# A gated cross-attention block: the first batch's loads, turned tiles and last weighing in another order

## The chip, the core and the metric

The kernel runs on one NeuronCore of a Trainium2 chip. The core has a matrix engine (TensorE, PE in the profile; its weight loads are PEld), a vector engine (VectorE, DVE), an activation engine (ScalarE, ACT), GpSimd (POOL), and SyncE (SP), which here only issues transfers. Each engine takes its own queue in order; between engines there are semaphores only. Transfers are issued from the queues of SyncE and ScalarE and run on 16 DMA engines. The metric is device time in microseconds (us) of one execution, lower is better.

## The reference, cut to what matters

```python
x = x + tanh(g_xattn) * xattn(layernorm(x), ctx, ctx, mask, Wq, bq, Wk, bk, Wv, bv, Wo, bo)
x = x + tanh(g_ffn) * ffn(layernorm(x), w_gate, w_up, w_down)

# xattn: 16 heads of 32; x is (8, 512, 512), ctx is (8, 77, 512)
q, k, v = query @ Wq + bq, key @ Wk + bk, value @ Wv + bv
probs = softmax(where(mask == 0, -1e9, q @ k.T / sqrt(32)))
attn = (probs @ v) @ Wo + bo
# ffn: 512 -> 1536 -> 512, weights are integers / 127
h = silu(x @ wg.T) * (x @ wu.T)
out = h @ wd.T
```

All is float32. There are eight batches of 512 rows.

## The kernel before

Products run in float16 with each operand split in a high and a low part (three products for one), so every operand is first scaled, copied to a high part (ScalarE) and a low part (VectorE or GpSimd). A batch goes through four chunks of four heads. In each chunk VectorE masks the scores, ScalarE takes exponentials, VectorE inverts their sums, GpSimd multiplies by them, ScalarE and VectorE make the high and low parts of the probabilities (`p16`), and a DMA transpose (a "turned tile" below) brings a tile of 128 rows into `pt16`. TensorE then weighs the values with the turned probabilities into `aux` (`weigh_values`), and ScalarE and VectorE split the result (`high_attn`, `low_attn`) for the output projection (`project`).

The order of the work is written out by hand. There is a long opening, then `first_batch`, which runs on all engines in some 20 steps `n`, with lists of steps that say what belongs to which (`WEIGH_STEP`, `V_STEP`, `SPLIT_STEPS`, `CLEAR_STEPS`), and then a loop in which the attention of batch b is interleaved with the feed-forward products of batch b - 1. In the opening and the first batch, all weights are loaded, their largest element is found (`largest`), made the same on all partitions by a product on TensorE (`across`), turned into a scale, and the weights are split. Keys of all batches are made in two halves of four batches (`keys`, `copy_keys`, `high_keys`, `low_keys`); the first batch's key blocks are copied within on-chip memory to `k_blocks` (semaphore `k_first`). Values are made one batch at a time in a pair of buffers (`copy_values`, `high_values`, `low_values`, `store_values`).

Names in the rows: `wu_lo<-in_wk` and `wd_lo<-in_ctx_t` are the loads of wk and of the context into room that later holds other weights; `wd_hi<-in_wv` is wv; `pt<-in_wq` is wq; `stage_a<-in_wg_t`, `stage_b<-in_wu_t`, `stage_a<-in_wd_t` are the gate, up and down weights; `xt<-xn` are the turned tiles of normalised x; `pt<-p` are turned probabilities.

What the change touches stands around these places. SP's opening issues x, wq, the biases, wk, two halves of context, and small things, then the four turned tiles of x, then wv, then the key blocks. ScalarE issues the gate load behind the split of wq (L852) and the up load behind the fourth query copy (L864). `k_stage` (the keys before their split) lies in the room of the gate's low part, so that part can be cleared only in step 4. In the first batch `turned_probs` gives one buffer for all chunks, so a chunk's tiles are turned only when the chunk before has been weighed. The last chunk is weighed whole, then projected.

## Time and profile before

| | us |
|---|---|
| median of 3 runs | 869.46 |
| lowest, highest | 868.38, 870.91 |
| the profiled execution's own time | 867.9 |
| its span, first to last instruction | 866.1 |
| TensorE busy in the span | 787.1 (91%) |
| VectorE, ScalarE, GpSimd busy | 584.7, 504.8, 328.1 |
| mean granted clock of TensorE (1 is full) | 0.968 |

The profile is that of one execution. Busy time is the time in which an engine had an instruction under way. A row of the timeline merges neighbouring instructions of one line and shape; in brackets it has the idle time of the engine before them and what ended it. A transfer's time runs from its issue to its landing.

### The profile page before, as it was taken

To read this page: it belongs to the slowest core of one execution; us is meant where nothing else is said; L and a number is where in the kernel's file an instruction comes from. 1 tells how busy PE (TensorE), PEld (TensorE's weight loads), DVE (VectorE), ACT (ScalarE), POOL (GpSimd) and SP (SyncE) were. 2 spreads that over 40 slices of the span, in tenths; PEclk is the share of its full clock that TensorE was granted. 3 is DMA by queue.
4 is the path that set the end of the run, shared out by engine and by line. 5 is a ranking of instruction groups with operands and counts; after the bars stand their busy time and mean duration, and the time that the engine had idled before them with its cause. 6 is when DMAs were issued, how large, how long until landed. Compare 5 with 4: busy or idle time off the path is not lost.

```text
span 866.1 us, 14425 instructions
## 1 busy us (share of the span) xinstructions
PE 787.1 (91%) x4244; PEld 351.0 (41%) x4244; DVE 584.7 (68%) x1174; ACT 504.8 (58%) x1542; POOL 328.1 (38%) x363
## 2 busy tenths in 40 slices
PE   3766723999999999999999999999999999999998
PEld 2332200444444444444444444444444444434443
DVE  6548683668677768677777767676777587855431
ACT  3237783499428952797169814993389428951330
POOL 2007354244353444255225442444335342552230
PEclk9889875999999999999999999999999999999999
DMA  8675757424663456344743475246533653553001
GB/s 301 166 249 155 207 114 147 95 63 74 135 144 83 77 113 156 96 93 86 175 108 64 93 169 135 48 89 149 128 82 73 135 138 89 91 110 73 12 1 49
DMA packets 236950, 98.89 MB, mean 114 GB/s; under 512 B 213896, under 2 KB 219640, under 8 KB 236792
## 3 DMA queue, kind: packets, MB, share of 16 engines
q1 hardware_dynamic: 231912, 83.63, 43.3%
q10 hardware_dynamic: 5008, 14.89, 5.2%
q8 instruction: 15, 0.25, 0.1%
q14 instruction: 15, 0.12, 0.0%
HBM read 36.46 MB, written 11.54 MB: 55 GB/s over the span
## 4 chain that ended last, share of the span: by engine, by line
PE 53%; ACT 20%; DVE 10%; issue 6%; DMA 6%; SPq 2%; POOL 1%; DVEq 1%; ACTq 1%; POOLq 0%
PE big L1318 31%; PE big L1500 19%; ACT prob L694 11%; ACT stage_b L720 3%; DMA stage_b<-p 2%; DVE stage_b L1089 2%; ACT p L704 2%; DVE stage_b L1098 2%; PE aux L1426 1%; SPq L406 1%; DVE prob L1061 1%; DMA k_blocks<-wu_hi 1%; ACT stage_a L727 1%; PE big L1346 1%; DMA pt<-in_wq 1%
## 5 line engine op out<-in xcount | busy, mean ns | idle before, releaser
L578 POOL TENSOR_TENSOR stage_a<-stage_b,stage_a 128x512 f16<-128x512 f32 x96 | 111.1, 1157 | 289.3 <-ACT stage_a L727 289.3
L694 ACT ACTIVATE prob<-prob,nmax 128x77 f32<-128x77 f32 x512 | 176.0, 348 | 17.6 <-DVE nmax L1068 17.6
L1318 PE MATMUL big<-xt,wg_hi 128*128 128x512 f16 x768 | 182.0, 380 | 0.0
L1318 PE MATMUL big<-xt,wu_hi 128*128 128x512 f16 x768 | 181.6, 379 | 0.0
L1500 PE MATMUL big<-wd_hi,stage_a 128*128 128x512 f16 x768 | 169.8, 379 | 0.3 <-POOL stage_a L578 0.3
L1089 DVE SCALAR_TENSOR_TENSOR stage_b<-stage_b,big 128x512 f32<-128x512 f32 x96 | 65.7, 684 | 94.1 <-ACT stage_b L720 91.5
L566 POOL TENSOR_TENSOR prob<-prob,rsums 128x308 f32<-128x308 f32 x128 | 94.2, 753 | 76.7 <-DVE rsums L1073 76.7
L1318 PEld LDWEIGHTS big<-xt,wu_hi 128*128 128x128 f16 x768 | 74.0, 98 | 93.3 <-issue 6.0
L1500 PEld LDWEIGHTS big<-wd_hi,stage_a 128*128 128x128 f16 x768 | 73.6, 98 | 94.2 <-issue 5.5
L1318 PEld LDWEIGHTS big<-xt,wg_hi 128*128 128x128 f16 x768 | 70.6, 98 | 84.7
L676 ACT ACTIVATE xn<-xa 128x512 f16<-128x512 f32 x60 | 35.1, 623 | 118.2 <-DVE xa L1016 98.6
L704 ACT ACTIVATE p<-prob 128x616 f16<-128x616 f32 x128 | 90.7, 713 | 19.1 <-POOL prob L566 16.0
L694 ACT ACTIVATION_READ_ACCUMULATOR prob<-prob,nmax 128x1 f32 x512 | 97.2, 190 | 0.0
L727 ACT ACTIVATE stage_a<-stage_b 128x512 f16<-128x512 f32 x96 | 60.0, 625 | 43.4 <-DVE stage_b L1098 43.2
L1318 PE MATMUL big<-xt,wq_hi 128*128 128x512 f16 x256 | 77.8, 386 | 6.4 <-DMA xt<-xn 6.4
L1098 DVE SCALAR_TENSOR_TENSOR stage_b<-stage_b,h_unscale,big 128x512 f32<-128x512 f32 x96 | 71.5, 745 | 10.7 <-PE big L1318 3.9
L720 ACT ACTIVATE stage_b<-big,tanh_scale 128x512 f32<-128x512 f32 x96 | 64.6, 673 | 17.4 <-PE big L1318 17.4
L1061 DVE SCALAR_TENSOR_TENSOR prob<-sc,score_scale,cap 128x308 f32<-128x308 f32 x128 | 62.5, 529 | 10.3 <-PE sc L1408 10.3
L589 POOL TENSOR_TENSOR x<-x,stage_b 128x512 f32<-128x512 f32 x28 | 41.4, 1484 | 71.6 <-DMA x<-in_x 71.6
L1077 DVE SCALAR_TENSOR_TENSOR p<-prob,p 128x308 f16<-128x308 f32 x128 | 61.2, 484 | 2.0 <-ACT p L704 2.0
L714 ACT ACTIVATE qa_hi<-aux 128x512 f16<-128x512 f32 x32 | 18.7, 585 | 63.6 <-PE aux L1426 63.6
L1068 DVE TENSOR_REDUCE nmax<-prob 128x8 f32<-128x616 f32 x64 | 50.9, 795 | 2.2
(134 smaller groups left out, 963.9 us busy)
## 6 DMA issues: line engine op xcount, KB each, us to landing
xa<-in_x SPq DMA_DIRECT2D x9, 1024.0 KB, 5.3
out<-x SPq DMA_DIRECT2D x28, 256.0 KB, 2.2
stage_a<-in_wg_t ACTq DMA_DIRECT2D x1, 3072.0 KB, 12.5
stage_b<-in_wu_t ACTq DMA_DIRECT2D x1, 3072.0 KB, 11.0
stage_a<-in_wd_t ACTq DMA_DIRECT2D x1, 3072.0 KB, 12.8
x<-in_x SPq DMA_DIRECT2D x12, 256.0 KB, 2.7
x<-in_x ACTq DMA_DIRECT2D x12, 256.0 KB, 2.7
wd_lo<-in_ctx_t SPq DMA_DIRECT2D x2, 616.0 KB, 10.9
```

The costliest lines, as they stand in the source:

```text
L566: pool.tensor_tensor(p3, p3, rsums[:, c % 2, t, :].unsqueeze(2).to_broadcast((P, HPC, CT)), ALU.mult).then_inc(prob_done, 1)
L578: pool.tensor_tensor(h_lo[:, m, :], hf[:, m % 2, :], h_hi[:, m, :], ALU.subtract).then_inc(h_lo_done, 1)
L694: ins = act.activation(cols, cols, ACT.Exp, bias=nmax[:, c % 2, t, j:j + 1], accum_out=psums[:, c % 2, t, j:j + 1])
L704: act.activation(high, p3.unsqueeze(2).to_broadcast((P, HPC, 2, CT)), ACT.Identity, scale=P_TOP).then_inc(p_hi_done, 1)
L720: act.activation(th[:, m % 2, :], gate_bank[m][:, :], ACT.Tanh, scale=tanh_scale[:, 0:1]).then_inc(tanh_done, 1)
L727: act.activation(h_hi[:, m, :], hf[:, m % 2, :], ACT.Identity).then_inc(h_hi_done, 1)
L1061: ins = dve.scalar_tensor_tensor(prob[:, c % 2, t, :].rearrange("p (h s) -> p h s", h=HPC), score_tile(t), score_scale[:, 0:1], cap_f[:, t ...
L1077: dve.scalar_tensor_tensor(p16[:, t, :, CT:2 * CT], prob[:, c % 2, t, :].rearrange("p (h s) -> p h s", h=HPC), P_TOP, p16[:, t, :, 0:CT], ...
L1089: dve.scalar_tensor_tensor(gt[:, m % 2, :], th[:, m % 2, :], 1.0, gate_bank[m][:, :], ALU.add, ALU.mult).then_inc(gt_done, 1)
L1098: dve.scalar_tensor_tensor(hf[:, m % 2, :], gt[:, m % 2, :], h_unscale[:, 0:1], up_bank[m][:, :], ALU.mult, ALU.mult).then_inc(hf_done, 1)
L1318: mm = pe.matmul(bank, lhs, rhs, start=(n == 0), stop=(n == len(pairs) - 1))
L1500: mm = pe.matmul(bank[:, :], lhs, rhs, start=(m == 0 and n == 0), stop=(m == MH - 1 and n == len(pairs) - 1))
```

## The change

- SP's opening: wk and the first half of the context come ahead of wq and the biases. TensorE makes three of the first four key products, then the maximum over partitions for wk, wq and bq, then the fourth.
- ScalarE copies two of the first keys ahead of the split of wq and two behind it; the gate load is issued behind these. The first keys are split after one query copy and no longer after two.
- SP waits for `k_first` before the load of x of batch 1, ScalarE before the up load. The load of wo is issued in step 3, after the low part of all keys.
- `k_stage` lies in `prob` and `x1`; the gate's low part is cleared by GpSimd in the opening.
- In the first batch, chunk 2 is turned into the second buffer, `pt16_too` (in the room of the up load), so chunk 3 waits for the weighing of chunk 1 and no longer for that of chunk 2. High and low part of the weighed values, and of the values, come one step later; the stores of values move by one step too.
- The last chunk of the first batch is weighed in two halves of 256 rows with a tile of the projection between them. The residual load moves from ScalarE to SP, behind the last turned tile.

```diff
-WQ, QB, WK, CX, KB, WV, WG, WU, WD, WO, VB = range(11)
+WK, WQ, QB, CX, KB, WV, WG, WU, WD, WO, VB = range(11)
...
-CLEAR_STEPS = {2: [(1, 0)], 3: [(1, 1)], 4: [(0, 0), (0, 1)], 17: [(2, 0)], 18: [(2, 1)]}
+CLEAR_STEPS = {2: [(1, 0)], 3: [(1, 1)], 17: [(2, 0)], 18: [(2, 1)]}
...
-        k_stage = early(wg_lo, (KD, B * CT))
...
+        k_stage = [t.rearrange("p k n -> p (k n)")[:, 0:KD * HALF * CT].rearrange("p (k n) -> p k n", k=KD)
+                   for t in (prob[:, 0], x1[:, :, :])]
...
-            return pt16_too if c % 2 and not (isinstance(b, int) and b == 0) else pt16
+            if isinstance(b, int) and b == 0:
+                return pt16_too if c == 2 else pt16
+            return pt16_too if c % 2 else pt16
...
                         sp.wait_ge(q_lo_done, KD)
+                    elif t == 0 and c == 1:
+                        sp.wait_ge(pv_done, 1)
+                    elif t == 0 and c == 2:
+                        sp.wait_ge(w_hi_done, HI_ORDER.index(WU) + 1)
+                        sp.wait_ge(w_lo_done, HI_ORDER.index(WU) + 1)
                     elif t == 0:
-
-                        sp.wait_ge(pv_done, c)
+                        sp.wait_ge(pv_done, 2)
                     turn_tile(0, c, t)
+                    if n - 3 in V_STEP:
+                        store_values(V_STEP.index(n - 3))
+                    if n == 4:
+                        load_values(0)
                     if n == 3:
-                        store_values(0)
-                        store_values(1)
-                        load_values(0)
-                    elif n - 2 in V_STEP:
-                        store_values(V_STEP.index(n - 2))
+
+                        sp.wait_ge(k_lo_done, 2)
+                        sp.dma_start(x1[:, :, :], wo.rearrange("(k p) n -> p k n", p=P)).then_inc(wo_loaded, 16)
...
+                sp.wait_ge(w_hi_done, HI_ORDER.index(WO) + 1)
+                sp.wait_ge(w_lo_done, HI_ORDER.index(WO) + 1)
+                sp.dma_start(x1[:, :, :], x_v[0]).then_inc(first_res_loaded, 16)
                 turn_layernorm(0, 1)
...
-            sp.dma_start(x1[:, :, :], wo.rearrange("(k p) n -> p k n", p=P)).then_inc(wo_loaded, 16)
+            sp.wait_ge(k_first, 16 * HPC)
             load_x(1)
...
-                    if n - 1 in V_STEP:
-                        low_values(V_STEP.index(n - 1))
+                    if n - 2 in V_STEP:
+                        low_values(V_STEP.index(n - 2))
...
             layernorm_scale1(0)
+            clear(0, 0)
+            clear(0, 1)
             first_batch()
...
-                    if n - 1 in WEIGH_STEP:
-                        high_attn(0, WEIGH_STEP.index(n - 1))
-                    if n - 1 in V_STEP:
-                        high_values(V_STEP.index(n - 1))
+                    if n - 2 in WEIGH_STEP[:KD - 1]:
+                        high_attn(0, WEIGH_STEP.index(n - 2))
+                    if n == 18:
+                        high_layernorm(0, 1)
+                    if n in (19, 20):
+                        high_attn_half(n - 19)
+                    if n - 2 in V_STEP:
+                        high_values(V_STEP.index(n - 2))
...
+            act.wait_ge(bias_loaded, 32)
+            copy_keys(0, 0)
+            copy_keys(1, 0)
             split_weights(WQ, wq_hi[:, :, :], pt_sb[:, :, :])
+            copy_keys(2, 0)
+            copy_keys(3, 0)
+
             act.dma_start(stage_a[:, :].rearrange("p (k n) -> p k n", k=KD),
                           wg_t.rearrange("(k p) n -> p k n", p=P)).then_inc(wg_loaded, 16)
...
+            act.wait_ge(k_first, 16 * HPC)
             act.dma_start(stage_b[:, :].rearrange("p (k n) -> p k n", k=KD),
                           wu_t.rearrange("(k p) n -> p k n", p=P)).then_inc(wu_loaded, 16)
...
+            def first_projection():
+
+                weigh_half(0)
+                pe.wait_ge(v_copied, B)
+                pe.wait_ge(k_copied, 2 * KD)
+                pe.wait_ge(w_lo_done, HI_ORDER.index(WO) + 1)
+                pe.wait_ge(half_lo_done, 1)
+                project(0, (0,))
+                weigh_half(1)
+                project(0, (1,))
+                pe.wait_ge(attn_lo_done, KD)
+                project(0, (2, 3))
...
-            across(GROUP_OF[WQ])
             pe.wait_ge(wk_loaded, 16)
             for c in range(KD):
+                if c == KD - 1:
+                    across(GROUP_OF[WQ])
                 keys(c, 0)
```

The new functions `weigh_half`, `high_attn_half` and `low_attn_half` do for 256 columns of `aux` what `weigh_values`, `high_attn` and `low_attn` do for 512; the first half has semaphores of its own.

Where the instructions stand, at three places. First ScalarE's opening: `xn` is the split x, `wg_lo` the copied keys in the kernel before, `pt` and `qa_hi` queries. Before:

```order
L676 ACTIVATE xn<-xa 128x512 x4
L662 ACTIVATE wq_hi<-pt,wscale 128x2048
L852 DMA stage_a<-in_wg_t 128x4x1536
L733 ACTIVATE wg_lo<-big,bk_sb 128x308 x3
L733 ACTIVATE wg_lo<-aux,bk_sb 128x308
```

And now, where `prob` takes the copied keys:

```order
L692 ACTIVATE xn<-xa 128x512 x4
L755 ACTIVATE prob<-big,bk_sb 128x308 x2
L678 ACTIVATE wq_hi<-pt,wscale 128x2048
L755 ACTIVATE prob<-big,bk_sb 128x308
L755 ACTIVATE prob<-aux,bk_sb 128x308
L878 DMA stage_a<-in_wg_t 128x4x1536
```

The gate load moved behind the fourth copy of keys, and two copies moved ahead of the split of wq.

Second, SP's first turned probabilities and value stores (`v_rows<-xt`). Before:

```order
L426 DMA_TRANSPOSE pt<-p 128x8x128
L385 DMA v_rows<-xt 77x2x512
L387 DMA v_rows<-xt 77x512
L385 DMA v_rows<-xt 77x2x512
L387 DMA v_rows<-xt 77x512
L394 DMA v<-v_rows 128x512
L396 DMA v<-v_rows 96x512
L396 DMA v<-v_rows 7x512
L426 DMA_TRANSPOSE pt<-p 128x8x128 x2
L385 DMA v_rows<-xt 77x2x512
L387 DMA v_rows<-xt 77x512
```

And now:

```order
L432 DMA_TRANSPOSE pt<-p 128x8x128
L391 DMA v_rows<-xt 77x2x512
L393 DMA v_rows<-xt 77x512
L465 DMA x<-in_wo 128x4x512
L432 DMA_TRANSPOSE pt<-p 128x8x128
L391 DMA v_rows<-xt 77x2x512
L393 DMA v_rows<-xt 77x512
L400 DMA v<-v_rows 128x512
L402 DMA v<-v_rows 96x512
L402 DMA v<-v_rows 7x512
L432 DMA_TRANSPOSE pt<-p 128x8x128 x2
L391 DMA v_rows<-xt 77x2x512
```

The store of values 1 now stands behind the wo load and the second tile, and the store of values 2 behind the fourth tile and no longer behind the third.

Third, SP's last turned tiles ahead of the loop. Before:

```order
L426 DMA_TRANSPOSE pt<-p 128x8x128
L385 DMA v_rows<-xt 77x2x512
L387 DMA v_rows<-xt 77x512
L426 DMA_TRANSPOSE pt<-p 128x8x128 x5
L406 DMA_TRANSPOSE xt<-xn 128x8x128 x8
```

And now:

```order
L432 DMA_TRANSPOSE stage_b<-p 128x8x128 x2
L391 DMA v_rows<-xt 77x2x512
L393 DMA v_rows<-xt 77x512
L432 DMA_TRANSPOSE pt<-p 128x8x128 x4
L476 DMA x<-in_x 128x4x512
L412 DMA_TRANSPOSE xt<-xn 128x8x128 x8
```

Chunk 2 now goes to the second buffer (`stage_b<-p`), chunk 3 to the first (`pt<-p`), and the residual load stands between the last turned probabilities and the turned x.

## Rows read from the trace of the kernel before

**Rows 1.** Busy by stretch: length, PE, PEld, DVE, ACT, POOL (count), clock, DMA, GB/s
```profile
31.40:56.43 25.03, 17.74 (x73) 9.22 (x74) 11.39 (x24) 8.80 (x12) 0.00 (x0) 0.84 0.53 188
56.43:136.06 79.63, 45.91 (x208) 18.56 (x208) 61.05 (x127) 59.90 (x177) 39.88 (x35) 0.82 0.58 159
136.06:146.47 10.41, 1.05 (x8) 0.17 (x9) 3.65 (x7) 1.38 (x2) 5.05 (x4) 0.50 1.17 217
146.47:170.48 24.01, 24.01 (x109) 10.37 (x109) 12.84 (x28) 9.01 (x13) 5.52 (x9) 0.89 0.38 63
170.48:866.10 695.62, 686.39 (x3814) 304.35 (x3812) 476.11 (x951) 418.19 (x1330) 273.16 (x304) 1.00 0.45 99
```

**Rows 2.** Timeline of TensorE, keys and first query product: start, length, line, tiles, idle
```profile
14.19 8.73 PE L1318 MATMUL big<-wd_lo,wu_lo 128*128 128x308 f32 x24 [0.95 <-DMA wd_lo<-in_ctx_t]
22.75 2.24 PE L1318 MATMUL aux<-wd_lo,wu_lo 128*128 128x308 f32 x8
...
31.40 1.01 PE L1318 MATMUL big<-xt,wq_hi 128*128 128x512 f16 x2 [6.41 <-DMA xt<-xn]
```

**Rows 3.** Timeline of TensorE, the first scores
```profile
56.43 0.44 PE L1408 MATMUL sc<-k_blocks,qa_hi 64*128 64x154 f16 x4 [7.29 <-DMA k_blocks<-wu_hi]
```

**Rows 4.** The chain that ended last, 0 to 60 us: start, length, what
```profile
1.27 8.26 DMA pt<-in_wq
...
46.01 10.28 DMA k_blocks<-wu_hi
```

**Rows 5.** Waits of VectorE, 57 to 136.1 us: us in total, times, longest
```profile
DVE prob L1061 <- PE sc L1408: 10.3, 2, 8.5
DVE qa_lo L1083 <- ACT qa_hi L714: 8.8, 3, 4.1
...
DVE xt L1050 <- PE big L1346: 1.5, 2, 0.9
```

**Rows 6.** The chain that ended last, 130 to 171 us: start, length, what
```profile
138.79 4.97 DMA pt<-p
...
144.00 1.07 PE aux L1426 x8
...
146.47 23.57 PE big L1318 x96
```

**Rows 7.** The page's part 6, DMA issues: count, KB each, median us to landing
```profile
stage_a<-in_wg_t ACTq DMA_DIRECT2D x1, 3072.0 KB, 12.5
stage_b<-in_wu_t ACTq DMA_DIRECT2D x1, 3072.0 KB, 11.0
...
pt<-p SPq DMA_TRANSPOSE x72, 3.1
...
wu_lo<-in_wk SPq DMA_DIRECT2D x1, 1024.0 KB, 9.3
```

**Rows 8.** DMA issues of narrow stretches, at 15.52, 82.07, 86.49 and 44.69 us
```profile
xt<-xn SPq DMA_TRANSPOSE x1, 12.5
...
pt<-p SPq DMA_TRANSPOSE x1, 6.2
...
pt<-p SPq DMA_TRANSPOSE x1, 9.5
...
k_blocks<-wu_hi SPq DMA_DIRECT2D x1, 38.5 KB, 2.2
```

**Rows 9.** Timeline of ScalarE and its queue, three places
```profile
14.85 2.00 ACT L662 ACTIVATE wq_hi<-pt,wscale 128x2048 f16<-128x2048 f32 x1 [0.28 <-DVE wscale L895]
14.86 0.46 ACTq L852 DMA_DIRECT2D stage_a<-in_wg_t  x1
...
45.03 0.40 ACTq L864 DMA_DIRECT2D stage_b<-in_wu_t  x1
...
87.28 0.72 ACT L704 ACTIVATE p<-prob 128x616 f16<-128x616 f32 x1 [2.44 <-POOL prob L566]
```

**Rows 10.** Timeline of VectorE, the largest element of wv
```profile
35.19 2.29 DVE L882 TENSOR_REDUCE amax<-wd_hi 128x1 f32<-128x2048 f32 x1 [8.49 <-DMA wd_hi<-in_wv]
```

More of the change, by code:

```diff
@@ L309, in attention_block @@
         pv_done = sem("pv_done")
+        half_weighed = sem("half_weighed")
+        half_hi_done = sem("half_hi_done")
+        half_lo_done = sem("half_lo_done")
         attn_hi_done = sem("attn_hi_done")
@@ L505, in _ @@
                 sp.dma_start(ctx_sb[:, :, cols], ctx_t[:, :, cols]).then_inc(ctx_loaded[half], 16)
+                if half == 0:
+                    sp.dma_start(pt_sb[:, :, :], wq.rearrange("(k p) n -> p k n", p=P)).then_inc(wq_loaded, 16)
+                    for dst, src in ((bq_sb, bq), (bk_sb, bk)):
+                        sp.dma_start(dst[:, :], src).then_inc(bias_loaded, 16)
             load_mask(0)
@@ L714, in high_attn, with high_attn_half @@
                 act.activation(qa_hi[:, c, :], aux[:, :], ACT.Identity, scale=1.0 / P_TOP).then_inc(attn_hi_done, 1)
+            def high_attn_half(r):
+                cols = slice(2 * P * r, 2 * P * (r + 1))
+                act.wait_ge(half_weighed if r == 0 else pv_done, 1 if r == 0 else KD)
+                act.activation(qa_hi[:, KD - 1, cols], aux[:, cols], ACT.Identity,
+                               scale=1.0 / P_TOP).then_inc(half_hi_done if r == 0 else attn_hi_done, 1)
             def tanh_gate(f, m):
@@ L739, in high_keys @@
                 act.wait_ge(scale_done, SCALE_ORDER.index(KB) + 1)
-                act.activation(k_hi[:, :, cols], k_stage[:, :, cols], ACT.Identity,
+                act.activation(k_hi[:, :, cols], k_stage[half], ACT.Identity,
                                scale=wscale[:, KB:KB + 1]).then_inc(k_hi_done, 1)
@@ L1084, in low_attn, with low_attn_half @@
                                          ALU.subtract).then_inc(attn_lo_done, 1)
+            def low_attn_half(r):
+                cols = slice(2 * P * r, 2 * P * (r + 1))
+                dve.wait_ge(half_hi_done if r == 0 else attn_hi_done, 1 if r == 0 else KD)
+                dve.scalar_tensor_tensor(qa_lo[:, KD - 1, cols], aux[:, cols], 1.0 / P_TOP, qa_hi[:, KD - 1, cols],
+                                         ALU.mult, ALU.subtract).then_inc(half_lo_done if r == 0 else attn_lo_done, 1)
             def gate_part(f, m):
@@ L1267, in _ @@
             moments1(0)
+            dve.wait_ge(wk_loaded, 16)
+            largest(WK, wk_sb.rearrange("p k n -> p (k n)"))
+            apply_layernorm1(0)
             dve.wait_ge(wq_loaded, 16)
@@ L1271, in _ @@
             largest(QB, bq_sb[:, :])
-            apply_layernorm1(0)
+            low_layernorm(0, 0, 0)
+            low_layernorm(0, 0, 1)
             weight_scales(WQ)
-            for t in range(TT):
-                low_layernorm(0, 0, t)
+            low_layernorm(0, 0, 2)
+            low_layernorm(0, 0, 3)
             query_scales()
             low_weights(WQ, wq_lo[:, :, :], pt_sb[:, :, :], wq_hi[:, :, :])
-            dve.wait_ge(wk_loaded, 16)
-            largest(WK, wk_sb.rearrange("p k n -> p (k n)"))
             for half in (0, 1):
@@ L1428, in weigh_values, with weigh_half, project @@
                 mm.then_inc(pv_done, 1)
-            def project(b):
-                pe.wait_ge(attn_lo_done, KD * (b + 1))
-                if isinstance(b, int) and b == 0:
-                    pe.wait_ge(v_copied, B)
-                    pe.wait_ge(k_copied, 2 * KD)
-                    pe.wait_ge(w_lo_done, HI_ORDER.index(WO) + 1)
-                for t in range(TT):
+            def weigh_half(r):
+                cols = slice(2 * P * r, 2 * P * (r + 1))
+                for t in (2 * r, 2 * r + 1):
+                    pe.wait_ge(p_turned[t], 16 * KD)
+                if r == 0:
+                    pe.wait_ge(attn_lo_done, KD - 1)
+                else:
+                    pe.wait_ge(half_lo_done, 1)
+                turned = turned_probs(0, KD - 1)
+                for a, rows in ((0, P), (1, ROWS_B)):
+                    for j in range(HPC):
+                        col = P * (KD - 1) + HD * j
+                        mm = pe.matmul(aux[HD * j:HD * (j + 1), cols], v16[0:rows, a, col:col + HD],
+                                       turned[0:rows, 2 * j + a, cols], start=(a == 0), stop=(a == 1))
+                mm.then_inc(half_weighed if r == 0 else pv_done, 1)
+            def first_projection():
[3 more added lines that the diff above has]
+                pe.wait_ge(w_lo_done, HI_ORDER.index(WO) + 1)
+                pe.wait_ge(half_lo_done, 1)
+                project(0, (0,))
[3 more added lines that the diff above has]
+                project(0, (2, 3))
+            def project(b, tiles=range(TT)):
+                if not isinstance(b, int) or b > 0:
+                    pe.wait_ge(attn_lo_done, KD * (b + 1))
+                for t in tiles:
                     if not isinstance(b, int) or b > 0:
```

46 lines of the change are left out of this document (16 added, 30 removed).

## The prediction, written before the changed kernel ran

> **What bounds the kernel now.** I read the busy time by stretch first [rows 1]. From 170.48 us on, TensorE is busy for 686.39 of 695.62 us, and the change touches nothing that runs there. So a gain or a loss has to be found ahead of the first gate product at 170.48, and whatever moves that point moves the end by as much. Four stretches lie ahead of it, each with its own limit.
>
> Opening, 0 to 31.40: TensorE has the keys' products done by 25 and stands still for 6.41 us, until the last of the four turned tiles of the normalised x lands [rows 2].
>
> Queries to first scores, 31.40 to 56.43 (25.03 us): TensorE is busy for 17.74 [rows 1]; the rest is one wait of 7.29 us for the blocks of the first keys [rows 3]. The chain of waits gives the last copy of these blocks 10.28 us from issue to landing [rows 4].
>
> Scores to the last split probabilities, 56.43 to 136.06 (79.63 us): TensorE has 45.91, ScalarE 59.90, VectorE 61.05 us of work [rows 1]. VectorE takes its queue in order and is the spine; what it waits for is in [rows 5].
>
> Last probabilities to output projection, 136.06 to 146.47 (10.41 us): a turned tile, a weighing, a split [rows 6]. From there TensorE runs without a gap up to 170.48.
>
> **How transfers share the engines** decides the first two stretches. A turned tile takes 3.1 us in the median [rows 7]. The one issued at 15.52, just behind the gate load of 14.86, took 12.5, as long as that load; one behind the down load (86.49) took 9.5; one just ahead of that load (82.07) took 6.2 [rows 7, 8]. A copy of key blocks issued at 44.69, just ahead of the up load of 45.03, took 2.2 us, the one at 46.01 took 10.28 [rows 4, 8, 9]. So here a small transfer issued behind a 3 MB load lands about when that load does, whichever queue it is on.
>
> **Opening.** The x, wk and first ctx loads now come first, wq after them. Before, ctx was fourth and TensorE began with the keys at 14.19 [rows 2]. Wq landed at 9.53 and wk at 3.03 + 9.3 = 12.3 [rows 4, 7], so one more 1 MB load costs 2.8 us, and the keys can begin at 11.4. Three products take 8.73 us [rows 2], to 20.1; the maximum over partitions of wk, wq and bq now stands behind them, an estimated 0.6, to 20.7; the fourth product takes 2.24, to 22.9. Wq's scale, and with it the split of tiles 2 and 3 of x, now waits for that maximum; one reduction, four tiny operations and one split make about 2 us of it (an estimate), so these two tiles are turned at about 22.8 and 24.1.
>
> The gate load comes in program order after the fourth copy of keys. But ScalarE's queue lets a load go once the instruction ahead has its wait met: before, it left at 14.86, 0.01 us after the split of wq began, which then ran for 2.00 us [rows 9]. So now it leaves at 22.9, beside tile 2 and 1.2 us ahead of tile 3. By the rule just read tile 3 lands with it: 22.9 plus 11.0 to 12.5 us [rows 7], I take 11.8, plus two tiles at an estimated 0.8 us each, plus 0.4 to TensorE: 36.7. **This stretch loses 5.3 us** (bounds: a gain of 0.8, if the tile takes only the 6.2 us of [rows 8] from 24.1; a loss of 6.3).
>
> **Queries to scores.** The up load and x of batch 1 now wait until the key blocks have landed, and the wo load until all keys are split, so a copy costs 2.2 and not 10.28. Is something else late? Wv lies behind the turned tiles in SP's queue. It had landed at 35.19 [rows 10], 3.8 us after TensorE got the last tile; now at about 40.5. From 35.19 to the last copy's issue at 46.01 it took 10.8 us; plus 2.2 the blocks are there at 53.5. TensorE, run through, needs 17.74 us from 36.7: 54.4. So TensorE sets the end, the blocks miss by a hair, and **7.3 us are gained**: first scores at 54.4, 2.0 earlier. Behind the new wait on SP stands the x load of batch 1, behind that on ScalarE the up load, a quarter split and a copy of keys; all are done between the blocks' landing and the first exponentials or, the loads, many steps ahead of their use.
>
> **Spine.** TensorE no longer stands still ahead of the scores, so it doesn't fall to half clock there (the stretch stood at 0.84 [rows 1]), and VectorE's second wait for scores, 1.8 of the 10.3 us (the first, 8.5, ends with the first scores [rows 5]), goes but for 0.2. GpSimd's clearing of the gate's low parts leaves these steps; ScalarE waited 2.44 us behind it [rows 9], off the spine, so I count nothing (at most 2.44). The larger part is the low part of the weighed values: three waits, 8.8 us, the longest 4.1 [rows 5], for ScalarE's high part. It now comes a step later, and in place of the longest wait VectorE does the up weights' scale and the largest of wo. What is late next? The store of values 2 now stands behind one more turned tile, issued behind the down load, so ScalarE's split of values 4 waits about as long as that load: 4 us by my count of steps, of which VectorE feels 2.1. The third weighing leaves 1.2 (splits of probabilities ahead of it on ScalarE), the last value products 0.8 of 1.5 [rows 5]. Sum: 1.6 + (8.8 − 3.3) + 0.7 = **7.8 us** (bounds 2, if the stores hold ScalarE longer, and 11). Smaller waits that go I set against new hand-offs.
>
> **Tail.** Before: the last tile landed 4.97 us after issue, beside the 1 MB residual load from ScalarE's queue; weighing, high part and low part filled 144.00 to 146.47 [rows 6]. Now the second buffer lets the four tiles be turned as they come, the residual load comes after them, and the first half weighing needs only tiles 0 and 1. Tile 1's split lies two splits, one low part and that 1.2 us ahead of the last, some 2.7 us, so with 3.1 us of turning its half can start 0.4 us behind the last split. Halves of the 2.47 us cost between 1.2 and 2.5; I take 2.0. The projection starts 2.4 us after the last split (1.6 to 3.5): **8.0 gained**. The moved residual load (3.1 us of turning, 2.8 of loading) lands near the end of the first projected tile; it delays VectorE's first residual by about 1 us and TensorE not at all.
>
> **To the gate.** 24.01 us [rows 1], without a gap [rows 6], plus the second half weighing: **0.5 lost**. The turned x of batch 1, now behind the residual load, still lands some us before its queries.
>
> Sum: −5.3 + 7.3 + 7.8 + 8.0 − 0.5 = 17.3. The profiled execution took 867.9 (span 866.1), so 850.6 there; it lies 1.6 below the median of 869.46, and against that median the forecast is 852.2.
>
> **Rivals.** *Transfers share evenly.* Then tile 3 is not held by the gate load: it lands 6.2 us after 24.1, the queries start at 30.6 and the scores at 48.3, 6.1 better: 846.1. Against it stand the rows of 9.5 us and more; for it the 6.2. The Trainium skill (DMA: Bandwidth & Descriptors, Queues, rings and completion order) has each DMA engine go round the queues packet by packet, which would be this case; the rows of 9.5 to 12.5 us don't look like it.
>
> *The spine's waits come back.* If the stores of values 2 and 3 hold ScalarE by 6 us and more, the spine gains 2, not 7.8: 858.
>
> *Slower.* The two value buffers become the chain: values 4 to 7 each wait on ScalarE for a store that stands behind a turned tile (3.1) and is itself an estimated 2.5 us from landing, with nothing to cover it: 4 × 5.6 = 22.4 us, 874.6. It decides once a store lands more than a whole step (79.63 us over 19 steps, 4.2) after its split's place. Before, no such wait of ScalarE lies on the spine, and only one or two of the four stores stand behind a load.
>
> *Nothing comes of it.* The opening loses as reckoned, the wv chain is late by 5 us more, and the spine gains 2: 7.3 − 5 + 2 + 8.0 − 5.3 − 0.5 leaves 6.5; with the longer tail and the worse opening 4.4; it takes the spine's whole gain and more to come within 2.6.
>
> **How the numbers follow.** A difference of 0.3% (2.6 us) is about what a measurement can tell from none. Chances: the forecast 0.62, even sharing 0.17, the waits come back 0.13, nothing 0.04, slower 0.04. The first three are all faster: faster 0.92, same 0.04, slower 0.04. The range goes from even sharing with the spine's better bound (846.1 − 3.2 = 843) to the returned waits with the longer tail and the worse opening (858 + 1.1 + 1.0, rounded up to 861).
>
> **What would show it.** Right: the first query product at 35 to 38, TensorE's wait ended by a turned tile; no wait ahead of the first scores, at 53 to 56; key copies of 2 to 3 us; VectorE's longest wait for the low part near 2; the projection 16 to 19 us ahead of 146.47, and the same 695 us after the first gate. Wrong: queries before 32 (even sharing), scores waiting for key blocks, or ScalarE standing 5 us ahead of the splits of values 4 and 5.

## The result and the profile after

The changed kernel takes 855.52 us (median of 4 runs, 853.95 to 859.24), the kernel before 870.17 beside it (4 runs): a ratio of 0.9841, 95% interval 0.9812 to 0.9870. That is 14.7 us faster, where 17.3 were forecast; the forecast of 852.2 is 3.3 us too low. The profiled execution of the changed kernel took 856.33 us, its span is 854.5, so between the two profiled executions it is 11.6 us. The kernel before was profiled in an execution of 867.9 us, faster than each of the four timed beside the change (868.38 to 870.91). So the stretches below explain 11.6 us, and fall 5.7 short of the forecast where the medians fall 2.6 short.

The busy time by stretch, cut where [rows 1] are cut (first query product, first scores, last split probabilities, projection, first gate product); columns as there.

```profile
0.00:35.87 35.87, 12.24 (x38) 8.52 (x39) 24.00 (x38) 7.10 (x10) 9.67 (x14) 0.88 0.80 263
35.87:53.61 17.74, 17.74 (x71) 9.12 (x72) 11.35 (x24) 8.98 (x12) 0.00 (x0) 0.86 0.23 64
53.61:130.79 77.18, 45.86 (x209) 18.41 (x208) 62.71 (x126) 59.05 (x176) 35.11 (x32) 0.79 0.71 203
130.79:134.40 3.61, 0.62 (x9) 0.20 (x10) 0.58 (x3) 1.35 (x3) 2.85 (x2) 0.50 1.30 150
134.40:158.81 24.41, 24.41 (x117) 10.21 (x117) 15.96 (x35) 10.18 (x14) 9.19 (x12) 0.89 0.70 148
158.81:854.50 695.69, 686.38 (x3814) 304.36 (x3812) 477.54 (x951) 418.32 (x1330) 273.48 (x304) 1.00 0.44 98
```

Beside [rows 1], in us gained:

| stretch | before | after | gained | forecast |
|---|---|---|---|---|
| opening, to the first query product | 31.40 | 35.87 | −4.47 | −5.3 |
| queries to first scores | 25.03 | 17.74 | 7.29 | 7.3 |
| spine, scores to last split probabilities | 79.63 | 77.18 | **2.45** | **7.8** |
| tail, to the projection | 10.41 | 3.61 | 6.80 | 8.0 |
| projection to the first gate product | 24.01 | 24.41 | −0.40 | −0.5 |

The sum is 11.67; the rest is as long as before. One term carries most of the miss: the spine.

**Opening.** The timeline of TensorE, keys and first query, answers to [rows 2]: the keys begin at 10.86 and the fourth product ends at 23.1, then TensorE stands still for 12.77 us.

```profile
10.86 9.50 PE L1352 MATMUL big<-wd_lo,wu_lo 128*128 128x308 f32 x24 [10.86 <-DMA wd_lo<-in_ctx_t]
20.20 0.83 PE L1394 MATMUL sc<-ident,amax 128*128 128x128 f32 x6
20.86 2.24 PE L1352 MATMUL aux<-wd_lo,wu_lo 128*128 128x308 f32 x8
35.87 1.01 PE L1352 MATMUL big<-xt,wq_hi 128*128 128x512 f16 x2 [12.77 <-DMA xt<-xn]
```

What it waits for is in the queues. ScalarE's queue, then the DMA issues at 23.2 us (the tile issued there is the third of four):

```profile
23.15 0.47 ACTq L878 DMA_DIRECT2D stage_a<-in_wg_t  x1
```
```profile
stage_a<-in_wg_t ACTq DMA_DIRECT2D x1, 3072.0 KB, 10.8
xt<-xn SPq DMA_TRANSPOSE x1, 11.4
```

The gate load leaves at 23.15 (said: 22.9). The third tile, issued just behind it, takes 11.4 us (12.5 in [rows 8]) and lands 0.7 us behind the load; the fourth, issued at 24.61, takes 10.9 and lands 1.6 us behind it.

**Queries to scores.** TensorE has no wait at all, 17.74 us of 17.74, as forecast. The four key copies, issued from 46.19 on, take 2.5 us in the median and have landed by 51.2; before, the last of them took 10.28 us [rows 4].

**Spine.** VectorE's waits from 53.61 to 130.79, beside [rows 5]; columns: us in total, times, longest.

```profile
DVE xt L1074 <- PE big L1380: 6.0, 3, 3.8
DVE qa_lo L1107 <- ACT qa_hi L730: 2.5, 2, 1.9
...
DVE prob L1085 <- PE sc L1442: 1.3, 2, 0.8
```

The wait for the low part of the weighed values (qa_lo) went from 8.8 to 2.5 us, a little more than forecast (3.3). The wait for value products (xt) was to shrink from 1.5 to 0.8 us; it grew to 6.0: 0.63 us for the products that TensorE began at 63.05, 1.52 for those of 85.18 and 3.84 for the last. And VectorE's own work grew from 61.05 to 62.71. TensorE's timeline shows where the value products come late:

```profile
84.29 0.44 PE L1442 MATMUL sc<-k_blocks,qa_hi 64*128 64x154 f16 x4 [9.31 <-DVE prob L1085]
...
85.18 5.38 PE L1380 MATMUL big<-wd_hi,wd_lo 128*77 128x512 f32 x8
...
93.91 0.62 PE L1460 MATMUL aux<-pt,v 128*32 128x512 f16 x8 [3.12 <-DMA pt<-p]
...
98.79 3.66 PE L1380 MATMUL big<-wd_hi,wd_lo 128*77 128x512 f32 x8
...
106.73 1.05 PE L1460 MATMUL aux<-pt,v 128*32 128x512 f16 x8 [1.89 <-DMA pt<-p]
107.70 6.07 PE L1380 MATMUL big<-wd_hi,wd_lo 128*77 128x512 f32 x8
```

VectorE's copy of the last ones, and ScalarE's first split of the down weights, which goes into the room of wv and so waits until the last value products have read it:

```profile
113.81 0.75 DVE L1074 SCALAR_TENSOR_TENSOR xt<-big,wscale,bv_sb 77x512 f32<-77x512 f32 x1 [3.84 <-PE big L1380]
```
```profile
113.86 1.48 ACT L779 ACTIVATE wd_hi<-stage_a 128x1536 f16<-128x1536 int32 x1 [4.48 <-issue]
```

In the kernel before, the same place, TensorE and then VectorE, which did not wait for these products at all:

```profile
111.59 0.62 PE L1426 MATMUL aux<-pt,v 128*32 128x512 f16 x8 [1.89 <-DMA pt<-p]
112.14 3.66 PE L1346 MATMUL big<-wd_hi,wd_lo 128*77 128x512 f32 x8
```
```profile
118.18 0.74 DVE L1050 SCALAR_TENSOR_TENSOR xt<-big,wscale,bv_sb 77x512 f32<-77x512 f32 x1
```

Eight such products take 3.66 us at full clock. Behind 9.31 us without work they took 5.38; the last ones are queued behind the second weighing, which stood 1.89 us at a turned tile, and then took 6.07. A standstill alone does not decide it: behind 3.12 us (ahead of the weighing at 93.91) they took 3.66, and so they did in the kernel before behind 1.89. The granted clock of these stretches (last three columns: clock, DMA share, GB/s):

```profile
85.18:90.56 5.38, 5.38 (x12) 0.67 1.07 349
94.46:98.12 3.66, 3.66 (x14) 1.00 0.57 127
107.70:113.77 6.07, 6.07 (x12) 0.60 0.69 160
```

**Tail.** The first half weighing and the projection, in place of 144.00 and 146.47 of [rows 6]:

```profile
132.75 0.62 PE L1476 MATMUL aux<-pt,v 128*32 128x256 f16 x8 [5.02 <-DMA pt<-p]
134.40 0.59 PE L1352 MATMUL big<-wo_hi,qa_hi 128*128 128x512 f16 x1 [1.03 <-DVE qa_lo L1113]
```

### The profile page after: what moved, and what is told of

Same layout as the page of the kernel before. It is cut to its first block, busy times and chain, and to the rows that moved or that the text cites. A ratio compares the mean times of both kernels' runs of the same rounds, so it can differ in the third digit from the quotient of the medians.

```text
span 854.5 us, 14444 instructions
## 1 busy us (share of the span) xinstructions
PE 787.3 (92%) x4252; PEld 350.8 (41%) x4252; DVE 592.1 (69%) x1175; ACT 505.0 (59%) x1543; POOL 330.3 (39%) x363
## 4 chain that ended last, share of the span: by engine, by line
PE 47%; ACT 16%; DVE 6%; issue 4%; DMA 3%; ACTq 0%; POOL 0%; DVEq 0%; SPq 0%; POOLq 0%
PE big L1352 27%; PE big L1560 19%; ACT prob L710 9%; ACT stage_b L743 3%; DMA stage_b<-p 3%; DVE stage_b L1119 2%; DVE stage_b L1128 2%; ACT p L720 2%; PE aux L1460 1%; ACT stage_a L750 1%; DVE prob L1085 1%; DVE nmax L1092 1%; DVE p L1101 1%; ACT qa_hi L702 1%; PE sc L1442 0%
## 5 line engine op out<-in xcount | busy, mean ns | idle before, releaser
L1046 DVE SCALAR_TENSOR_TENSOR xn<-xa,xn 128x512 f16<-128x512 f32 x60 | 53.9, 928 | 0.7
L1135 DVE SCALAR_TENSOR_TENSOR x<-big,out_scale,x 128x512 f32<-128x512 f32 x28 | 20.9, 746 | 45.7 <-PE big L1560 45.7
## 6 DMA issues: line engine op xcount, KB each, us to landing
stage_a<-in_wg_t ACTq DMA_DIRECT2D x1, 3072.0 KB, 10.8
```

## The experiments

Times are medians; the kernel before ran beside each of three sets (experiments 1 to 4: 870.16 us; 5, 6, the three edits of 10 and the two together of 9: 870.22; the rest: 868.95). The changed kernel ran again in the last set only, at 855.71; elsewhere its first 855.52 stands for it.

**1. Gate load behind the turned tiles.**

```diff
+            for t in range(TT):
+                act.wait_ge(x_turned[0][t], 16)
             act.dma_start(stage_a[:, :].rearrange("p (k n) -> p k n", k=KD),
```

> The changed kernel with one edit: ScalarE issues the gate load only after the four turned tiles of the normalised x have landed. Theory (a small transfer issued behind a 3 MB load lands about when that load does): the tiles issued at 23.24 and 24.61 land in 3 to 4 us instead of 11.4 and 10.9, the first query product starts at 28.0 instead of 35.87, the first scores at 45.8 instead of 53.61 (TensorE runs 17.74 us through), and the time falls by 7.8 us to about 847.7 (847 to 850). Rival (the tiles were slow by themselves, or share evenly with the load): they still take 9 us or more, first query at 34 to 36, 855.5. Second rival (the gate load, now landing at 39 instead of 33.9, or wv beside it, is what is late next): queries at 28 but scores no earlier than 50, 852.

Measured: 847.84 us (846.97 to 849.00), ratio 0.9739 (0.9709 to 0.9769). The four tiles take 3.3 us in the median, the first query starts at 28.12 and the first scores at 46.22 (−7.75 and −7.39 against the changed kernel).

```profile
xt<-xn SPq DMA_TRANSPOSE x4, 3.3
```
```profile
28.12 1.01 PE L1354 MATMUL big<-xt,wq_hi 128*128 128x512 f16 x2 [5.04 <-DMA xt<-xn]
```

Every step lies within half a microsecond of the theory's number: the tiles were slow because of the load, and the load had time. That the 12.5 us of [rows 8] have the same cause was not tried; the packets in that trace, further down, speak for it.

**2. Down load two steps later.**

```diff
-                    if n == 5:
+                    if n == 7:
                         act.wait_ge(w_hi_done, 2)
```

> The changed kernel with one edit: ScalarE issues the down load two steps later (step 7 instead of 5), so that the turned tiles 2 and 3 of the probabilities (80.24 and 83.43) are issued ahead of it. Theory (these two tiles, 12.6 and 10.1 us behind the down load, hold the first weighing at 93.91 and with it VectorE): they land in 3 to 5 us, the first weighing starts at 91 or earlier, ScalarE's 2.94 us wait for the turned tile goes, VectorE's 1.95 us wait for the first low part shrinks below 1; 1.5 us better, about 854 (852.5 to 855.5). Rival (the first weighing is not what VectorE feels; the down weights are late instead, as VectorE reads them at 100.15 and they would land at 100 to 102): no gain or a loss of 1 to 2 us, 855.5 to 857.5.

Measured: 853.59 us (852.34 to 856.73), ratio 0.9820 (0.9785 to 0.9854): some 1.9 us better, though the intervals overlap. The two tiles, issued at 80.24 and 83.43 in the changed kernel, took 3.5 and 6.5 us in place of 12.6 and 10.1, the first weighing starts at 90.06 with no wait for a tile, and VectorE's wait for the low part falls from 2.5 to 0.5. VectorE never waits for the down weights, so the rival's price didn't come. The spine is 73.60 us long, 3.6 shorter than in the first profile; but the profiled execution is the fastest of its four. VectorE's waits for value products are 3.3 us in place of 6.0, that for the last ones 1.49 in place of 3.84, though TensorE's order is unchanged.

**3. Last value products ahead of the second weighing.**

```diff
+                    if n == V_STEP[-1]:
+                        values(B - 1, 0)
+                        values(B - 1, 1)
                     if n in WEIGH_STEP:
                         weigh_values(0, WEIGH_STEP.index(n))
...
-                    if n in V_STEP[1:]:
+                    if n in V_STEP[1:-1]:
```

> The changed kernel with one edit: on TensorE the last value products (values 7) stand ahead of the second weighing instead of behind it. Theory (the spine's missing gain lies in VectorE's 3.84 us wait for these products at 113.81, since TensorE stood 1.89 us at a turned tile ahead of the weighing that is queued in front of them, then took 1.05 for the weighing and 6.07 for them at half clock): they start at 104.9 and end by 109 to 111, the wait falls below 0.5, 3.5 us better, about 852 (851 to 853.5). Rival (the wait only moves: the second weighing and its high part then come 4 us later and VectorE waits for its second low part instead): under 1 us better, 854.7 to 855.5.

Measured: 851.52 us (850.50 to 851.54), ratio 0.9780 (0.9751 to 0.9809): 4.0 better. VectorE's waits, and TensorE at the place:

```profile
DVE qa_lo L1107 <- ACT qa_hi L730: 2.2, 2, 1.6
DVE xt L1074 <- PE big L1380: 1.8, 3, 0.9
```
```profile
104.10 3.66 PE L1380 MATMUL big<-wd_hi,wd_lo 128*77 128x512 f32 x8
107.69 0.62 PE L1460 MATMUL aux<-pt,v 128*32 128x512 f16 x8
```

Right behind the scores, with no standing still, the products run at full clock, and the weighing no longer waits either. The wait for value products drops from 6.0 to 1.8, the spine to 73.52. VectorE no longer waits for the last value products, nor ScalarE for the room of wv. So 3.7 of the 5.35 us that the spine fell short lay here, and they don't come back elsewhere.

**4. The last weighing whole again.**

```diff
-                weigh_half(0)
+                weigh_values(0, KD - 1)
...
-                pe.wait_ge(half_lo_done, 1)
-                project(0, (0,))
-                weigh_half(1)
-                project(0, (1,))
                 pe.wait_ge(attn_lo_done, KD)
-                project(0, (2, 3))
+                project(0)
```

(With it ScalarE's and VectorE's two halves are one part each at step 20.)

> The changed kernel with one part undone: the last weighing, its high part and its low part whole again, after all four turned tiles. Theory (the halves let the projection start two tiles early): the projection waits for the last turned tile (136.2) plus the 2.5 us of weighing and two parts, so it starts at 138.8 instead of 134.40, and the first gate product and the end come 4.0 us later (4.4 less the second half weighing that no longer interrupts the projection): 859.5 (858.5 to 860.5). Rival (the halves gain little, since the rest of the projection waits for the second half all the same, or the tiles land earlier when nothing else is issued): under 1.5 us, 855.5 to 857.

Measured: 858.97 us (855.43 to 859.84), ratio 0.9856 (0.9820 to 0.9892): 3.5 worse. The tail is 8.79 us (last split probabilities at 128.93) against 3.61, so the halves are worth 5.2 of it:

```profile
135.16 1.05 PE L1460 MATMUL aux<-pt,v 128*32 128x512 f16 x8 [9.30 <-DMA pt<-p]
137.72 0.59 PE L1352 MATMUL big<-wo_hi,qa_hi 128*128 128x512 f16 x1 [1.51 <-DVE qa_lo L1107]
```

The first part of this execution, the same instructions as in the changed kernel, went better: the last value products at 108.25 took 3.66 us at a granted clock of 1.00, VectorE waited 1.02 us for them and not 3.84, and the spine was 75.0 us. That hides 2 us of the loss in the profiled execution.

**5. One buffer of turned probabilities again** (chunks 2 and 3 wait for the weighing before them).

```diff
-                return pt16_too if c == 2 else pt16
+                return pt16
...
-                    elif t == 0 and c == 1:
-                        sp.wait_ge(pv_done, 1)
-                    elif t == 0 and c == 2:
-                        sp.wait_ge(w_hi_done, HI_ORDER.index(WU) + 1)
-                        sp.wait_ge(w_lo_done, HI_ORDER.index(WU) + 1)
                     elif t == 0:
-                        sp.wait_ge(pv_done, 2)
+                        sp.wait_ge(pv_done, c)
```

> The changed kernel with one part undone: one buffer of turned probabilities again, so that the turning of chunks 2 and 3 waits for the weighing of the chunk before. The prediction's reason (the second buffer lets the last four tiles be turned as they come): without it the first of them is held as before and the tail grows by 3 to 4 us: 859. Rival, from the changed kernel's trace (the third weighing ends at 127.73; the first tile of chunk 3 was issued at 125.76 and the second, which the first half waits for, at 128.87 anyway): the first tile is issued 2 us later, the second 0.2 later, and the time is the same within 1 us: 855.5 to 856.5.

Measured: 857.71 us (854.11 to 859.22), ratio 0.9851 (0.9806 to 0.9897): not to be told from the changed kernel. The tail is 4.33 us against 3.61. So my reason for the tail's gain is not what made most of it: the second buffer lets the first tile go some 2 us sooner, but the second tile, which the half waits for, is ready only 0.7 us sooner (1.9 us behind the last split and not 2.6). In the other runs that have the second buffer and the halves, the tail goes from 3.05 to 4.19, so that 0.7 is not shown either.

**6. The up load let go early,** in experiment 1's kernel, where the queries end early enough for it to matter.

```diff
-            act.wait_ge(k_first, 16 * HPC)
             act.dma_start(stage_b[:, :].rearrange("p (k n) -> p k n", k=KD),
```

> The first experiment's kernel (gate load behind the turned tiles) with the hold on the up load undone: ScalarE issues the up load without waiting for the first key blocks. In that kernel the query products end at about 42, the four copies of key blocks were issued at 39.30, 40.09, 41.42 and 42.07 and landed in 2.2 to 2.9 us, and the up load left at 44.28. Theory (a small transfer behind a 3 MB load lands with it): the up load now leaves near 41.5, the last one or two copies take some 10 us, the first scores slip from 46.22 to about 53, and the time is 6 us worse than the 847.8 of that kernel, about 854 (851 to 855). Rival (the transfers share, or the load leaves too late to matter): copies of 3 to 4 us, scores by 48, 847.8 to 849.5.

Measured: 851.18 us, in two groups (847.22, 848.35 and 854.00, 854.17), against 847.84. In the profiled execution, one of the long ones, the load left at 41.08, 0.13 us behind the last copy's issue; that copy took 8.6 us, and the scores waited 4.47 us for it.

```profile
41.08 0.41 ACTq L889 DMA_DIRECT2D stage_b<-in_wu_t  x1
```
```profile
k_blocks<-wu_hi SPq DMA_DIRECT2D x1, 38.5 KB, 8.6
```
```profile
49.65 0.44 PE L1443 MATMUL sc<-k_blocks,qa_hi 64*128 64x154 f16 x4 [4.47 <-DMA k_blocks<-wu_hi]
```

So being issued 0.13 us ahead is not enough for a copy to be safe. With the hold the four times lie within 2.0 us, without it within 7.0; which copies were late in the short executions no trace shows. The load left with the start of the fourth query copy (41.07). In the changed kernel that one starts at 49.57, 0.6 us behind the last key copy's issue at 48.97, so what the hold is worth there is open; it was not tried.

**7. High and low parts of the first three weighings a step earlier again.**

```diff
-                    if n - 2 in WEIGH_STEP[:KD - 1]:
-                        low_attn(0, WEIGH_STEP.index(n - 2))
+                    if n - 1 in WEIGH_STEP[:KD - 1]:
+                        low_attn(0, WEIGH_STEP.index(n - 1))
```

(and the same for the high part on ScalarE)

> The changed kernel with one part undone: the high and low parts of the first three weighings one step earlier again, on ScalarE and VectorE. Theory (the later step lets VectorE do other work while ScalarE's high part comes; before, the three waits were 8.8 us, after, 2.5): the waits are 7 to 9 us again, the spine 4 to 6 us longer, but part of it covers the waits for the last value products (6.0 in all) which shrink: 3 to 5 us worse, 858.5 to 860.5. Rival (the work only changes places, VectorE waits elsewhere instead): within 1.5 us, 854 to 857.

Measured: 857.36 us (853.93 to 860.02), ratio 0.9850 (0.9823 to 0.9878), beside 855.71 for the changed kernel in the same set: 1.7 worse, intervals overlapping. The waits for the low part are 4.3 us, the longest 3.9, not 7 to 9, and the spine is 79.72 us, 2.5 longer. The later step thus makes up about 1.8 of the 6.3 us by which these waits fell; what brought the rest was not separated.

**8. The changed kernel once more.**

> The changed kernel itself once more, for a second profile of the spine. Theory (of the 3.84 us that VectorE waited for the last value products, the part by which these took 6.07 us at half clock instead of 3.66 comes and goes from one execution to the next, since TensorE's standing still ahead of them differs by a microsecond): the profiled wait is anywhere from 1.0 to 3.9, and the spine from 75.0 to 77.2; single times spread by up to 5 us, the median 854.5 to 857.5. Rival (the wait belongs to the order alone): wait 3.5 to 4, spine 77 again.

Measured: 855.71 us (6 runs, 852.68 to 857.59), ratio 0.9830 (0.9803 to 0.9857). The second profile has the wait for the last value products at 3.96 us, the spine 76.9. This pair does not show that the wait comes and goes. Other profiles with the same order of work from the scores up to there do: it was 1.02 us in experiment 4, 2.44 in 1, 2.59 in 5 and 3.93 in the first kernel of 9, and the products took 3.66 us in experiment 4 and 4.81 in 5. Whether the spread of 5 us in single runs comes from it stays open.

**9. GpSimd's clears out of the opening.** Alone, and, in experiment 1's kernel, together with an earlier maximum over partitions:

```diff
             layernorm_scale1(0)
+            pool.wait_ge(w_lo_done, 1)
             clear(0, 0)
...
-                if c == KD - 1:
+                if c == KD - 2:
                     across(GROUP_OF[WQ])
```

> The changed kernel with one edit: GpSimd's two clears behind the low part of wq, all else as it is. VectorE's first instruction of the normalisation is back at 0.54 us and the first two tiles of x are turned 3 us earlier, but the scale of wq still waits for the maximum over partitions behind TensorE's third key product at 20.2, and the last two tiles still stand behind the gate load. Theory (the 4.2 us are covered by these products): first query at 35 to 36, 855.5, within 1 us. Rival (VectorE's hold is what the opening lost): first query 2 to 4 us earlier, 852 to 853.5.

> The first experiment's kernel with two more edits: GpSimd's two clears of the gate's low parts behind the low part of wq instead of right behind the first row statistics, and TensorE's maximum over partitions of wk, wq and bq one key product earlier. In the changed kernel VectorE's first instruction of the normalisation took 4.78 us (11.28 to 16.06) where it takes 0.54 before, and the two clears ran on GpSimd from 10.53 to 15.77. Theory (the clears hold VectorE's instruction until they end): the instruction is back at 0.54, the largest of wq is done at 15.9 instead of 19.6, the wq scale and the turned tiles 2 and 3 come some 2.8 us earlier, first query at 25.3 instead of 28.1, and the time falls from 847.8 to 845 (844.5 to 846.5). Rival (the instruction waited for something else, a transfer landing in the same memory for one): it stays above 4 us, TensorE stands still ahead of the earlier maximum, first query at 28 to 30.5, 848 to 850.

Measured: alone 853.42 us (852.08 to 856.24) beside 855.71, with the first query at 35.95 and the profile's span at 854.4: the intervals overlap, and nothing can be told apart. Both edits in experiment 1's kernel: 843.64 us (843.16 to 843.97) against 847.84, first query at 24.79, scores at 41.74. The rows are in the last section. The clears cost VectorE 4.2 us in the changed kernel's opening, and nothing of it was seen, since TensorE's key products and then the gate load were later still.

**10. Together.** Experiments 1, 2 and 3 in one, and all five edits in one:

> The three edits of the first three experiments together: gate load behind the turned tiles (7.7 us better alone), down load two steps later (1.9), last value products ahead of the second weighing (4.0). If each removes a wait of its own, 855.5 less 13.6 is 842; the last two both shorten the same wait of VectorE for the last value products (1.5 us of it was left with the down load moved), so I expect 843.5 (842 to 845). Rival (the second and third are one gain): 844 to 846. Second rival (the down load, two steps later in a quicker kernel, now makes VectorE wait for it): 846 or more.

> The three edits together (843.4) and the two of the opening (clears behind the low part of wq, the first maximum over partitions one key product earlier), which alone took the first experiment's kernel from 847.8 to 843.6. If they add: 843.4 less 4.2 gives 839.2 (838 to 841). Rival (the loads, all 3 us closer to their use, are late in the quicker kernel: VectorE waits for the gate or the down load): 841.5 to 844.

Measured: 843.42 us (842.32 to 844.75), ratio 0.9699 (0.9662 to 0.9735), and 839.74 us (6 runs, 838.54 to 842.07), ratio 0.9654 (0.9630 to 0.9678). The first has a spine of 71.6 us, near the 71.8 that the prediction gave the changed kernel (79.63 − 7.8). The five edits are 16.0 us better than the changed kernel beside them, and the rest of the program is what it was:

```profile
42.74:114.85 72.11, 44.74 (x209) 18.00 (x208) 64.08 (x127) 60.50 (x178) 35.03 (x32) 0.81 0.78 221
...
142.03:837.90 695.87, 686.39 (x3816) 304.34 (x3812) 475.62 (x951) 418.10 (x1330) 271.37 (x304) 1.00 0.44 99
```

## Why the prediction was right or wrong

**Right, opening.** The chain of steps held: fourth key product to 23.1 (said 22.9), gate load with it, last tile 1.6 us behind the load (said 1.6), 4.5 us lost (said 5.3). The 0.8 is the load's time: 10.8 us where I took 11.8. Experiment 1 shows the cause by taking it away. (My worse bound for this stretch, 22.9 + 12.5 + 1.6 + 0.4, is a loss of 6.0, not 6.3.)

**Right, queries to scores.** TensorE sets the end and no copy is late: 7.29 for 7.3. Experiment 6 shows what the hold guards against.

**Wrong, spine: the term "the last value products 0.8 of 1.5".** All of VectorE's waits for value products measured 6.0 us where I left 0.8; that is 5.2 of the 5.35 us missing. The 1.5 of [rows 5] were not waits for the last products: in the kernel before VectorE waited 0.63 us for the second and 0.87 for the fifth of the eight, and not at all for the last. The first two stayed (0.63 and 1.52), and the last became 3.84. I did not go through TensorE's queue at that place: the last products stand behind the second weighing, the weighing behind a turned tile, and the tile behind VectorE's own split of probabilities, two steps ahead of VectorE's copy of these products. When VectorE came through those two steps with fewer waits, this loop was what was late next. The clock made it longer: 6.07 us in place of 3.66 is 2.4 of the 3.84, and 5.38 in place of 3.66 lies behind the 1.52 us wait for the products of 85.18. In experiment 4, where the last products ran at full clock, the wait was 1.02. I had counted the clock for the scores' stretch alone; in the spine it went from 0.82 to 0.79. Experiment 3, which breaks the loop, gives 4.0 us back. The order in TensorE's queue is not the whole cause: in experiment 2 the tiles of the first weighing landed sooner, the order stayed, and the wait was 1.49 us.

The spine's other terms: the second wait for scores left 0.6 us of 1.8 (said 0.2); the low part better by 0.8 (2.5 left, not 3.3), but my reason for it, the later step, is only 1.8 of the 6.3 us gained there by experiment 7. The forecast ScalarE wait for the store of values was small (1.6 us in all); what I had not seen in its place is VectorE's work, 1.7 us more, mostly in the splits of probabilities (mean 562 ns against 474; below). The rival of returned waits had the spine's size about right (a gain of 2) by another mechanism than the one that came.

**Mis-sized, tail: 6.8 for 8.0.** The projection starts 3.61 us behind the last split, not 2.4. The second tile's split lies 2.0 us ahead of the last (said 2.7), its turning took 3.8 (said 3.1), the half weighing and its parts 1.7 (said 2.0). Of my two reasons one stands: the halves are worth 5.2 us (experiment 4), the second buffer 0.7 at most, which is within what the tail varies by (experiment 5).

**Right, the stretch to the gate:** 0.4 for 0.5.

Of the signs that I had named for being right, one missed: the projection came 12.1 us ahead of 146.47, not 16 to 19, and that is the spine's shortfall with the smaller ones of the tail and the opening.

**The rival of even sharing** was priced wrongly. I took "each DMA engine goes round the queues packet by packet" to mean that a tile would keep 6.2 us beside a load. Its packets say otherwise. In experiment 1, four tiles make up nearly all the packets from 20.3 to 27.75 us, and the gate load has 528 of its own queue from 27.83 to 39.98 (packets, MB, share):

```profile
DMA packets 4241, 1.08 MB, mean 145 GB/s; under 512 B 4224, under 2 KB 4224, under 8 KB 4241
```
```profile
q10 hardware_dynamic: 528, 3.15, 66.3%
```

4224 / 4 is 1056 packets for a tile, all under 512 B, and 528 of about 6 KB for the load. In the changed kernel they go one for one: from 27.0 to 33.0 us SyncE's queue, which holds the third and the fourth tile, got 367 packets through and the load's queue 377. From 24.6 to 27.0 the load went nearly alone (115 packets to 4); why the tile's packets began so late the trace does not show. So the load was through when the third tile had nearly two thirds of its packets left. These are short, over 500 in half a microsecond from 33.5 on, and the tile landed 0.7 us behind the load. In the kernel before it is the same: 194 and 194 packets from 22.0 to 25.5, beside the tile that took 12.5 us. And so it is for the key copy of experiment 6: no packet of its queue from 42.0 to 44.25 (88 of the load's), then 271 of its 272 (four copies made 1088) from 44.25 to 48.75, beside 288 of the load's. Taking turns by packets is thus even in packets and far from even in time.

The Trainium skill (DMA: Bandwidth & Descriptors, Queues, rings and completion order) has each DMA engine go round the queues packet by packet. The trace agrees with it in these three places, so that its sentence was no rival at all: it goes with the late landing that I forecast. What held the first packets of tile and copy for some microseconds stays open.

## What to carry to other kernels

Before a large load is started early, ask what small transfer will be issued behind it, and who waits for that one; here a small transfer of many short packets landed with the load, so a load with slack belongs behind the small transfers that have none. When waits are taken from an engine that takes its queue in order, follow the loops that close on it (here its split, a turned tile, a weighing, products, its copy) and re-time the partner's queue: the loop, not the old list of waits, says what is late next. And price products that follow a standstill at both clocks: here the same eight took from 3.66 to 6.07 us, and with them a wait from 1.02 to 3.84.

## What the runs showed that was not expected

**Two clears on GpSimd held a VectorE instruction until they had ended.** In the changed kernel's opening, VectorE and GpSimd:

```profile
11.28 5.69 DVE L1035 TENSOR_SCALAR xa<-xa,mv,rstd 128x512 f32<-128x512 f32 x3
```
```profile
10.53 5.25 POOL L610 MEMSET wg_lo<- 128x3072 f16 x2
```

The first of the three instructions ran from 11.28 to 16.06, 4.78 us where such a one takes 0.54, and ended 0.3 us behind the clears (10.53 to 15.78). It started inside the first clear and got nothing between the two. With the clears moved, four of them take 1.91 us, in both kernels of experiment 9:

```profile
11.30 1.91 DVE L1038 TENSOR_SCALAR xa<-xa,mv,rstd 128x512 f32<-128x512 f32 x4
```

The largest-element reduction ahead of it, running from 9.11 to 11.36 and thus beside the first clear for 0.8 us, was not held. The Trainium skill (SBUF — State Buffer, Who interferes with whom) has the two engines share one pair of ports, which some VectorE instructions, tensor_scalar in certain modes among them, take as an exclusive lock against GpSimd: the second to come stands fully still. It lets a reduction out of that on trn2. The trace agrees with both, though it does not show the mode. Not every instruction is held: a clear from 66.82 to 69.47 ran beside a split of probabilities that took its usual 0.45 us.

A second place, in the spine: a low part of values on GpSimd took 2.36 us (elsewhere 1.15) from 70.10 and VectorE's split of probabilities 1.69 (mostly 0.45) from 71.45; they end at 72.46 and 73.14, one behind the other. That the one held the other is argued from these rows, not tried.

```profile
70.10 2.36 POOL L587 TENSOR_TENSOR xt<-xt 77x512 f16<-77x512 f32 x1
```
```profile
71.45 1.69 DVE L1101 SCALAR_TENSOR_TENSOR p<-prob,p 128x308 f16<-128x308 f32 x1
```

**Tiles held beside a load also held their queue.** With four tiles issued beside the gate load, SyncE's issues took 11.16 us; the wv load behind them left at 31.60, and in experiment 1 at 25.91.

```profile
20.39 11.16 SPq L412 DMA_TRANSPOSE xt<-xn  x4
31.60 0.58 SPq L527 DMA_DIRECT2D wd_hi<-in_wv  x1
```
